# Cross-attention on one core: minus the row maximum copied into the score banks ahead of the products, and the sweeps moved to their own pair of banks

**Profile.** The page is one execution under the profiler, slowest core; times in us unless marked ns, Lnnn a source line. Parts: engine busy times, 40 slices in busy tenths (PEclk is TensorE's granted clock), DMA queues, the critical chain, the costliest instruction groups (busy, mean ns, idle before and its releaser), DMA issues.

```text
span 505.1 us, 6935 instructions
## 1 busy us (share of the span) xinstructions
PE 473.1 (94%) x2784; PEld 280.2 (55%) x2784; DVE 316.6 (63%) x335; ACT 201.9 (40%) x253; POOL 337.6 (67%) x207
## 2 busy tenths in 40 slices
PE   4989999999999999999999989999999999989932
PEld 4755566566556656655655656555565665534412
DVE  3665475666856566585756657576766668675345
ACT  3333444354344434434434344443443443444410
POOL 4516757696675867867586866878488765767951
PEclk9999999999999999999999999999999999999975
DMA  8400010000100000000100001000100000000101
GB/s 280 133 4 1 21 32 21 13 22 0 32 21 12 22 25 28 1 10 22 32 22 12 21 1 34 19 10 22 32 21 12 1 1 12 1 12 0 53 0 42
DMA packets 14799, 13.41 MB, mean 27 GB/s; under 512 B 1072, under 2 KB 13744, under 8 KB 14768
## 3 DMA queue, kind: packets, MB, share of 16 engines
q1 hardware_dynamic: 14768, 12.98, 8.1%
HBM read 11.93 MB, written 1.05 MB: 26 GB/s over the span
## 4 chain that ended last, share of the span: by engine, by line
PE 88%; DVE 4%; POOL 3%; ACT 2%; DMA 1%; issue 1%; POOLq 0%; SPq 0%; DVEq 0%; ACTq 0%
PE heads L438 22%; PE st L418 19%; PE aux L353 14%; PE aux L377 10%; PE st L396 8%; PE st L424 5%; PE aux L459 5%; POOL ksum L279 3%; PE aux L447 3%; ACT probs L564 2%; PE aux L344 1%; DMA y<-in_x 1%; DVE piece L641 1%; DVE aux L662 1%; DVE stats L688 1%
## 5 line engine op out<-in xcount | busy, mean ns | idle before, releaser
L279 POOL TENSOR_TENSOR ksum<-ksum,probs 128x1024 f32<-128x1024 f32 x96 | 228.4, 2379 | 96.8 <-ACT probs L564 89.6
L564 ACT ACTIVATE probs<-st 128x1024 f32<-128x1024 f32 x128 | 127.1, 1027 | 174.8 <-PE st L424 174.3
L641 DVE TENSOR_REDUCE piece<-st 128x2 f32<-128x1024 f32 x128 | 150.9, 1220 | 57.5 <-PE st L396 57.5
L438 PE MATMUL heads<-probs,v 128*64 128x512 f32 x512 | 124.1, 605 | 0.8 <-ACT probs L564 0.8
L438 PEld LDWEIGHTS heads<-probs,v 128*64 128x64 f32 x512 | 30.8, 136 | 61.2 <-issue 57.6
L279 POOL TENSOR_TENSOR ksum<-probs 128x1024 f32<-128x1024 f32 x16 | 38.2, 2391 | 38.5 <-ACT probs L564 38.5
L418 PE MATMUL st<-q_hi,k_hi 64*128 64x512 f32 x256 | 59.2, 456 | 3.5 <-DVE piece L641 3.1
L662 DVE RECIPROCAL aux<-aux 128x512 f32<-128x512 f32 x16 | 53.9, 3367 | 13.2 <-PE aux L447 13.0
L418 PEld LDWEIGHTS st<-q_hi,k_hi 64*128 64x128 f32 x256 | 24.5, 183 | 62.4 <-DVE piece L641 41.2
L396 PE MATMUL st<-k_hi,q_hi 64*128 64x512 f32 x256 | 49.6, 453 | 3.5 <-ACT probs L564 2.2
L418 PE MATMUL st<-q_lo,k_hi 64*128 64x512 f32 x256 | 51.5, 391 | 0.0
(11 more groups left out here) (69 smaller groups left out, 605.7 us busy)
## 6 DMA issues: line engine op xcount, KB each, us to landing
wqk_raw<-in_L_xattn_W_qs SPq DMA_DIRECT2D x16, 128.0 KB, 2.1
wqk_raw<-in_L_xattn_W_ks SPq DMA_DIRECT2D x16, 128.0 KB, 2.3
ctx_raw<-in_ctx SPq DMA_DIRECT2D x4, 512.0 KB, 7.1
wv_raw<-in_L_xattn_W_vs SPq DMA_DIRECT2D x8, 256.0 KB, 3.2
wo_raw<-in_L_xattn_fc_w SPq DMA_DIRECT2D x16, 128.0 KB, 2.0
y<-in_x SPq DMA_DIRECT2D x2, 512.0 KB, 5.7
out<-y SPq DMA_DIRECT2D x2, 512.0 KB, 2.8
fcb_row<-in_L_xattn_fc_b SPq DMA_DIRECT2D x1, 128.0 KB, 6.9
```

The source lines that it names most:

```text
L279: eng.tensor_tensor(ksum[n % 2][:, :, :], left[:, :, :], probs[c % 4][:, :, :], ALU.add).then_inc(ksum_done, 1)
L438: last = nc.tensor.matmul(heads[head * DH:(head + 1) * DH, :], v[n // 2 % 2][:, kt, at:at + DH], probs[c % 4][:, head, :], start=(kt == 0) ...
L564: nc.scalar.activation(probs[c % 4][:, :, :], st[c % 2][:, :].rearrange("p (h q) -> p h q", h=2), ACT.Exp).then_inc(exp_done, 1)
L641: nc.vector.tensor_reduce(piece[n % 2][:, half, :, qt], st[s % 2][:, :].rearrange("p (h k) -> p h k", h=2), AX.X, ALU.max, negate=True).th ...
```

**Starting point.**

| | before |
|---|---|
| median of 3 runs | 507.19 us (506.09 to 507.56) |
| profiled execution | 506.96 us, span 505.1 us |
| TensorE (PE) busy | 473.1 us, 94% |
| VectorE (DVE) busy | 316.6 us, 63% |
| ScalarE (ACT) busy | 201.9 us, 40% |
| GpSimd (POOL) busy | 337.6 us, 67% |
| chain that ended last | PE 88%, DVE 4%, POOL 3%, ACT 2% |

**Computes.**

```python
qh = (q @ W_qs).reshape(B, Lq, N_HEAD, K_DIM)
kh = (k @ W_ks).reshape(B, k.shape[1], N_HEAD, K_DIM)
vh = (v @ W_vs).reshape(B, v.shape[1], N_HEAD, V_DIM)
attn = jnp.einsum('bqhd,bkhd->bhqk', qh, kh) / temperature
attn = jax.nn.softmax(attn, axis=-1)
out = jnp.einsum('bhqk,bkhd->bqhd', attn, vh).reshape(B, Lq, N_HEAD * V_DIM)
x = out @ fc_w + fc_b + residual
return (x - mu) * jax.lax.rsqrt(var + LN_EPS) * ln_g + ln_b
```

**Modification.** Minus the maximum no longer comes in by a product for every chunk. VectorE puts the eight columns of minus the maximum on diagonals, TensorE multiplies them by ones once a phase, and ScalarE copies the result (1024 columns wide) to SBUF; then ScalarE copies it into the `st` bank ahead of each chunk's products, which add to it. The sweeps leave the `st` banks: each goes to the one double bank `pair`, whose halves also serve k, the turns and the output projection; q, k's second half, V and the denominators have the bank `single`. In each group one sweep stands ahead of the scores and one behind them. The denominators are copied to SBUF by ScalarE and their reciprocals taken there in two halves.

```diff
             def sweep(s):
...
-                if s >= AHEAD:
-                    eng.wait_ge(exp_done, s - AHEAD + 1)
+                if s >= FIRST:
+                    take(("sweep", s))
...
-            def max_rows(n):
-                to = take(("max", n))
-                eng.wait_ge(neg_done, n + 1)
-                nc.tensor.transpose(to[:, 0:P], negmax[:, :], ident[:, :]).then_inc(aux_done, 1)
+            def spread_max(n):
+                to = take(("seed", n))
+                eng.wait_ge(diagonal_done, n + 1)
+                for head in range(2):
+                    last = nc.tensor.matmul(to[:, head * 512:(head + 1) * 512], ones_r[:, :],
+                                            diagonal[:, head * QT:(head + 1) * QT, :].rearrange("p t c -> p (t c)"),
+                                            start=True, stop=True)
+                last.then_inc(aux_done, 1)
 
             def scores(c):
...
+                eng.wait_ge(seeded, c + 1)
...
-                if kt == 0:
-                    eng.wait_ge(negrow_done, n + 1)
-                for head in range(2):
-                    rows = slice(head * DH, (head + 1) * DH)
-                    last = nc.tensor.matmul(st_bank(c % 2, head), ones_r[rows, :],
-                                            negrow[n % 2][rows, :, :].rearrange("p t c -> p (t c)"),
-                                            start=False, stop=True)
...
             for n in range(PHASES):
                 for g in range(BLOCKS):
                     c = KT * n + 2 * g
+                    sweeps = sweeps_of(BLOCKS * n + g)
+                    sweep(sweeps[0])
                     scores(c)
                     scores(c + 1)
+                    sweep(sweeps[1])
                     if g == 0 and prepares(n):
                         project_q(n + 2)
                         project_k(n + 2, 0)
                     if g == 1 and prepares(n):
                         project_k(n + 2, 1)
-                    if g in (1, 2) and values_of(n):
-                        project_v(values_of(n), 2 * (n % 2) + g - 1)
...
+                    if g in (2, 3) and values_of(n):
+                        project_v(values_of(n), 2 * (n % 2) + g - 2)
+                    if g == seed_group(n):
+                        spread_max(n + 1)
...
-                    sweep(c + AHEAD)
-                    sweep(c + AHEAD + 1)
                     times_v(c)
                     times_v(c + 1)
...
+            def seed_scores(c):
...
+                if c >= 2:
+                    eng.wait_ge(exp_done, c - 1)
...
+                nc.scalar.activation(st[c % 2][:, :].rearrange("p (h q) -> p h q", h=2), seed[n % 2][:, :, :],
+                                     ACT.Copy).then_inc(seeded, 1)
...
                 exps(c + 2)
                 exps(c + 3)
                 if prepares(n):
                     k_hi(n + 2, 1)
...
+                seed_scores(c + 4)
...
+                seed_scores(c + 5)
...
+                pieces(s[1][0])
+                pieces(s[1][1])
                 if prepares(n):
                     k_lo(n + 2, 1)
...
+                if seed_group(n) == 2:
+                    negate_max(n + 1)
+                    put_on_diagonal(n + 1)
+                if n:
+                    reciprocals(n - 1, 0)
...
+                pieces(s[2][0])
+                pieces(s[2][1])
```

More of the change, by code:

```diff
@@ L20 @@
 SWEEPS = 2 * QT
-AHEAD = SWEEPS + 2
+FIRST = SWEEPS
+EXTRA = 4
 GROUPS = PHASES // 2
@@ L26 @@
 TURNS = CC + 2 * CC
-RING = 3
+PAIR, SINGLE = (0, 1), (2,)
 def prepares(n):
@@ L42, in turns_second, with sweeps_of, seed_group @@
     return 1 <= n <= TURNS // 2
+def sweeps_of(gg):
+    return [FIRST + 3 * gg + i for i in range(3)] if gg < EXTRA else [2 * gg + FIRST + EXTRA + i for i in range(2)]
+def seed_group(n):
+    return None if n + 1 == PHASES else 3 if n == 0 else 2
 def uses_in_order():
[L47 to L50, removed]
-    for n in range(PHASES):
[L52 to L67, removed]
@@ L68, in uses_in_order @@
-    return order + [("den", PHASES - 1), ("out", PHASES - 1, 0), ("out", PHASES - 1, 1)]
-ORDER = uses_in_order()
-USE = {key: i for i, key in enumerate(ORDER)}
+    start = [("turn", 0, g) for g in range(TURNS)]
+    start += [("q", 0), ("k", 0, 0), ("k", 0, 1)]
+    start += [("v", 0, j) for j in range(QT)]
+    start += [("q", 1), ("k", 1, 0), ("k", 1, 1)]
+    order = [(key, (i % 3,)) for i, key in enumerate(start)]
+    order += [(("seed", 0), PAIR)]
+    for n in range(PHASES):
+        for g in range(BLOCKS):
+            sweeps = [(("sweep", s), PAIR) for s in sweeps_of(BLOCKS * n + g) if s < SWEEPS * PHASES]
+            order += sweeps[:2]
+            if g == 0 and prepares(n):
+                order += [(("q", n + 2), SINGLE), (("k", n + 2, 0), (0,))]
+            if g == 1 and prepares(n):
+                order += [(("k", n + 2, 1), SINGLE)]
+            if g == 1 and turns_second(n):
+                order += [(("turn", 1, 2 * (n - 1)), (0,)), (("turn", 1, 2 * (n - 1) + 1), (1,))]
+            if g in (2, 3) and values_of(n):
+                order += [(("v", values_of(n), 2 * (n % 2) + g - 2), SINGLE)]
+            if g == seed_group(n):
+                order += [(("seed", n + 1), PAIR)]
+            if g == 3 and n:
+                order += [(("out", n - 1, 0), (0,)), (("out", n - 1, 1), (1,))]
+            if g == 0 and n:
+                order += [(("den", n - 1), SINGLE)]
+            order += sweeps[2:]
@@ L75, in build, with uses_before @@
+    last = PHASES - 1
+    return order + [(("den", last), SINGLE), (("out", last, 0), (0,)), (("out", last, 1), (1,))]
+ORDER = uses_in_order()
+PLACE = dict(ORDER)
+USE = {key: i for i, key in enumerate(key for key, _ in ORDER if key[0] != "sweep")}
+def uses_before():
+    holder, before = {}, {}
+    for key, banks in ORDER:
+        before[key] = sorted({holder[i] for i in banks if i in holder})
+        holder.update((i, key) for i in banks)
+    return before
+BEFORE = uses_before()
 def build(nc, x, ctx_in, W_qs, W_ks, W_vs, fc_w, fc_b, ln_g, ln_b, out):
@@ L104, in build @@
         piece = [sb(f"piece{s}", [P, 2, 2, QT]) for s in range(2)]
-        negmax = sb("negmax", [P, P])
-        negrow = [sb(f"negrow{s}", [P, QT, P], F32R) for s in range(2)]
-        mask = sb("mask", [P, QT, P])
+        negmax = sb("negmax", [P, 2 * QT])
+        diagonal = sb("diagonal", [P, 2 * QT, P], F32R)
+        seed = [sb(f"seed{s}", [P, 2, LQ]) for s in range(2)]
         o_raw = sb("o_raw", [P, LQ])
+        den = sb("den", [P, LQ])
         o_part = [sb(f"o_{part}", [P, LQ], F32R) for part in ("hi", "lo")]
@@ L121, in build @@
         heads = pb("heads")
-        aux = [pb(f"aux{i}") for i in range(RING)]
+        pair = pb("pair", 1024)
+        single = pb("single")
         def st_bank(i, head):
@@ L127, in bank, with sweep_banks @@
         def bank(key):
-            return aux[USE[key] % RING]
+            at = PLACE[key]
+            return single if at == SINGLE else pair[:, at[0] * 512:(at[-1] + 1) * 512]
+        def sweep_banks(s):
+            return st[s % 2] if s < FIRST else pair
         x_in = [sem(f"x_in{b}") for b in range(B)]
@@ L144, in build @@
         sweep_done, piece_done = sem("sweep_done"), sem("piece_done")
-        neg_done, negrow_done = sem("neg_done"), sem("negrow_done")
+        neg_done, diagonal_done = sem("neg_done"), sem("diagonal_done")
+        seed_kept, seeded = sem("seed_kept"), sem("seeded")
         st_done, exp_done = sem("st_done"), sem("exp_done")
         ksum_done = sem("ksum_done")
-        heads_done, heads_kept = sem("heads_done"), sem("heads_kept")
+        heads_done, heads_kept, den_kept = sem("heads_done"), sem("heads_kept"), sem("den_kept")
         recip_done, norm_done = sem("recip_done"), sem("norm_done")
@@ L165, in emptied @@
                 "v": lambda: (v_kept, QT * n + key[2] + 1),
-                "den": lambda: (o_lo, n + 1),
+                "den": lambda: (den_kept, n + 1),
                 "out": lambda: (y_done, 2 * n + key[2] + 1),
-                "max": lambda: (negrow_done, n + 1),
+                "seed": lambda: (seed_kept, n + 1),
+                "sweep": lambda: (piece_done, n + 1),
             }[kind]()
@@ L290, in _ @@
             split_wqk(0)
[L291 to L295, removed]
             split_wv(0)
@@ L328, in take @@
             def take(key):
-                if USE[key] >= RING:
-                    eng.wait_ge(*emptied(ORDER[USE[key] - RING]))
+                for other in BEFORE[key]:
+                    eng.wait_ge(*emptied(other))
                 return bank(key)
@@ L385, in sweep @@
                     return
-                qt, half = divmod(i, 2)
-                if i == 0:
-                    eng.wait_ge(qk_hi, 3 * n + 3)
-                if s >= AHEAD:
-                    eng.wait_ge(exp_done, s - AHEAD + 1)
+                half, qt = divmod(i, QT)
+                if qt == 0:
```

(199 more changed lines are left out.)

7 lines of the change are left out of this document (1 added, 6 removed).

**Outcome.**

| | before | after |
|---|---|---|
| median | 506.70 us (506.09 to 507.56, 4 runs) | 575.98 us (573.15 to 577.14, 4 runs) |
| profiled execution: span | 505.1 us | 571.3 us |
| mean granted TensorE clock | 0.982 | 0.918 |

The account below looks back on a forecast made before the run. TensorE's work and new waits bound the kernel: 483 us if TensorE stays full, but sweep waits lengthen phases, adding 13 us, about 4 for turns and row statistics, less about 5 at the ends; 518 us predicted, range 491 to 532.

Parts of the forecast that it names:

- a wait for VectorE at the sweeps: One double bank: a group's second sweep waits until VectorE has reduced the first; late in the third group, 2.6 us.
- the saving: TensorE, per phase: eight chunks save 1.9 us, small transpose about 0.1, diagonal products add about 0.5; net 1.5, 24 in all.
- VectorE's chain by durations: Third group, after second group's scores: k_hi 2.6 us, k_lo 0.7, negation 0.55, diagonal 1.2, half reciprocal 1.7, piece 1.2: 8.1.
- The longer waiting forecast for the three phases with the turns: TensorE's third-group wait exceeds 2.6 us in the three phases with turns; about 4 us for turns and row statistics.
- It stands 2.6 us, in some 13 phases: TensorE, third group: scores through at 5.5 us, VectorE's first piece at 8.1, so TensorE idles 2.6 us.
- ScalarE's load: ScalarE, per phase: eight copies of about 1 us, one more for seed, one for denominators; some 21 us of 27, fits.
- The 0.5 us a phase that the forecast added for the seed's copy: ScalarE: about 0.5 us a phase lost where the seed's copy stands ahead of two fills.
- 26.6 + 0.5 + 2.6 us: Phase length: 26.6 us, seed's copy 0.5, sweep wait 2.6; over 29 us, about 1 more than now, 13 us.
- a credit of 5 us for the first and last phases: First and last two phases: about 5 us taken off the total.
- The way that was named for a faster end: VectorE's second-group work ends sooner than counted, the sweep finds its bank free: about 487 us; faster overall had chance 0.27.

**Why the prediction was wrong.**

The forecast of 518 us named the right cause, a wait for VectorE at the sweeps. Two terms of its sum failed: the wait was taken at 2.6 us a phase and measured 4.14 in most, and the slower clock behind it was put at nothing and cost some 25 us.

**The main cause of the loss.** All sweeps share one double bank, so the second sweep of the third group waits until VectorE has reduced the first; VectorE has the low part of k (k_lo), the negation, the diagonal and half a reciprocal ahead of it in its list. TensorE stands 49.9 us at this one wait, 4.1 to 4.2 us in nine of 13 phases, and behind it the clock falls to its lower level. With nothing but VectorE's list in another order the kernel took 525.5 us instead of 576.0; the kernel before took 508.2 beside it.

**Right: that this wait would come, where, and that it would outweigh the saving.** The forecast counted VectorE's chain by durations and found TensorE through its scores at 5.5 us and the piece at 8.1. The chain that ended last runs through just these instructions in this order, with the scores at 5.7 us and the piece at 9.8. The longer waiting forecast for the three phases with the turns (the transposes of the inputs) came in one of them: the wait was 2.40, 4.23 and 2.40 us there, with another of 0.8 each ahead of a sweep.

**Right in kind, too small in size: the wait.** The step was "It stands 2.6 us, in some 13 phases". It stands 4.14 in most, 3.84 in the mean. The negation was taken at its mean of before, 0.55 us, and the diagonal at 1.2; they took 2.17 and 1.57 us. Both read two operands from SBUF. The negation starts at 250.19 and ends at 252.36, and two sums of GpSimd run from 247.41 to 252.33:

```profile
247.41 4.92 POOL L316 TENSOR_TENSOR ksum<-ksum,probs 128x1024 f32<-128x1024 f32 x2 [3.56 <-ACT probs L595]
...
250.19 2.17 DVE L712 TENSOR_TENSOR negmax<-piece 128x8 f32<-128x8 f32 x1
...
252.39 1.57 DVE L721 TENSOR_TENSOR diagonal<-ident,negmax 128x1024 fp32r<-128x1024 f32 x1
252.97 2.12 POOL L285 TENSOR_TENSOR wqk_lo<-wqk_raw,wqk_hi 128x512 fp32r<-128x512 f32 x1
```

With GpSimd's sums of the third and fourth chunk cut to 16 columns the two took 0.30 and 1.23 us, and the wait was 1.94 us. The Trainium skill, page "SBUF — State Buffer", section "Who interferes with whom", says that a VectorE instruction with two SBUF inputs contends with a GpSimd instruction that reads SBUF, and that the port pair which the two engines share is an exclusive lock. The trace agrees: 2.17 us beside the sums and 0.16 with none beside it, for eight columns. The mean of 0.55 in the profile before was a mix of 0.15 and 0.68 us in most phases, so the contention was already to be seen there (one of 0.68 us ended at 203.58, and GpSimd's sum at 203.55); how long it lasts depends on when the instruction meets a sum, and the change moved it into the middle of one in nine phases. This is worth some 16 us of the forecast's miss (49.9 less 13 x 2.6).

**Missing: the clock.** The sum stopped at the length of the wait. Behind it the granted clock is 0.57 over 7.2 us of full work in a phase with one of the longest falls, and the 12 products that make V take 2.86 us instead of 1.63. With the gap filled by 16 products of no use the clock stayed full, a phase took 31.40 us where it had taken 34.09, and the kernel 551.1 instead of 576.0 us. So some 25 us of the 69 are the price of work at 1.2 GHz instead of 2.4, and not of the wait itself. The Trainium skill, page "TensorE: Matmul & The Clock Gate", section "What's actually happening", gives these as the gate's two states and says that activity releases the throttle. The fall behind the gaps and its absence when they are filled agree.

**Missing: phase 0.** The forecast took the first phase for slightly cheaper. It is 8.6 us longer. The first seed has to go through the diagonal, the products, a copy to SBUF and a copy back before any score can start, and the scores start 2.4 us later than before (36.19 against 33.78). From 28 to 42 us the granted clock is 0.76, where it was 1.00. The phase has twelve sweeps for eight before, and three of them wait 1.3 us each for a piece at the one double bank. No run tests how the 8.6 us divide among these.

**Right: the saving, and ScalarE's load.** The forecast took a pair of removed products at 0.23 us, 1.9 us a phase, and 1.5 net. Taking only these products out of the kernel before gave 484.9 instead of 508.4 us, 1.7 us in most phases. Net of what the change adds, a phase at full clock less its waits is 27.3 to 27.7 us in the variants of the changed kernel, against 28.7 before: 1.0 to 1.5 us. ScalarE's copies took 1.02 us each, near the 1 us assumed, and with them ScalarE is at 60%. The 0.5 us a phase that the forecast added for the seed's copy did not come: from 75 to 505 us TensorE does not wait for one of ScalarE's copies.

**A slip in the sum, and luck.** A phase was given as 26.6 + 0.5 + 2.6 us, "about 1 us more than now". Now is 28.7, and less 1.5 that is 27.2 and not 26.6; so the sum should have come to 1.6 us more, 21 us in 13 phases and not 13. This 8 us too little and the 0.5 us a phase for the seed's copy too much nearly cancel, by luck. With half a reciprocal moved ahead of k_lo in VectorE's list, the wait was 2.56 us, and the phases whose clock stayed full took 30.0 us, near the forecast's 29.7.

The forecast was 518 us with an upper bound of 532, and 576 was measured. The longer wait (16 us), the clock (25), phase 0 (9), and a credit of 5 us for the first and last phases that did not come make 55 of the 58 us between. The way that was named for a faster end, VectorE ending in time for the third group's sweep, did not come by itself. With VectorE's list in another order the sweep's wait was gone in six phases, and the kernel was still 3.4% slower than before: these phases came to 28.7 us, what they took before. Two smaller waits on the same bank (0.7 and 0.3 us) took up 1.0 us of the saving in each.

**What to carry to other kernels.**

When a buffer with one slot is read by an engine that works a fixed list, write down what stands ahead of its reader in that list and sum it against the writer's next need; the order of that list alone was worth 50 us here. A wait of a few microseconds on TensorE has to be priced with the slower clock that can follow it; here this added up to 2.7 us to a wait of 4.1. A small VectorE operation with both operands in SBUF is to be priced with what is left of the GpSimd operation that it may meet, not at its own mean: here 2.17 us and not 0.55.

**What the runs showed of the hardware that was not expected.**

A negation of 8 columns took 2.17 us beside a GpSimd sum of 1024 columns, and 0.16 us away from one. The block goes both ways: GpSimd's subtraction that makes the low part of a weight (`wqk_lo`) took 2.12 us when it started while the diagonal ran, and 1.28 us with no such neighbour.

The clock fell behind all nine gaps of 4.1 to 4.2 us, behind one of two gaps of 2.40 us in the same run, behind gaps of 2.55 us in some phases and not in others of one run, and behind eight gaps of 1.93 or 1.94 us in another. With VectorE's list in another order it fell behind one gap of 1.85 us and stayed full behind another of 1.85 and one of 1.88. These runs give no length of a gap that would be safe.
